# Causal mask of the maximum pass added by TensorE, block maxima of a bank taken in one VectorE operation

**Profiler page.** One profiled execution on the slowest core, in us unless ns is written; L12 is line 12 of the kernel. 1 busy time (PEld: TensorE's weight loads), 2 busy tenths in 40 slices (PEclk: granted clock), 3 DMA queues, 4 the chain that ended last, 5 costly groups with the idle time before them and its releaser, 6 DMA issues.

```text
span 947.6 us, 22944 instructions
## 1 busy us (share of the span) xinstructions
PE 871.3 (92%) x7495; PEld 621.9 (66%) x7495; DVE 758.6 (80%) x3072; ACT 697.9 (74%) x1540; POOL 693.8 (73%) x839
## 2 busy tenths in 40 slices
PE   2769999999999999999999999999999999999984
PEld 2656667666666666666676666666667676676653
DVE  4437889888888888988888888888888888898752
ACT  3334787777887887777788788777778878877663
POOL 7100887878888878887887888788788887888840
PEclk9875999999999999999999999999999999999987
DMA  5745555565556655556455655556555565555300
GB/s 164 259 106 135 116 124 118 128 141 124 118 118 139 141 123 118 119 134 140 113 126 120 141 135 125 118 118 139 134 120 118 127 141 132 117 121 124 75 7 12
DMA packets 84797, 116.70 MB, mean 123 GB/s; under 512 B 30852, under 2 KB 34500, under 8 KB 83908
## 3 DMA queue, kind: packets, MB, share of 16 engines
q1 hardware_dynamic: 84680, 115.25, 51.7%
HBM read 9.09 MB, written 4.26 MB: 14 GB/s over the span
## 4 chain that ended last, share of the span: by engine, by line
PE 74%; DVE 10%; ACT 7%; SPq 4%; DMA 2%; issue 2%; DVEq 0%; ACTq 0%
PE m_bank L852 18%; PE o_bank L887 15%; PE s_bank L870 15%; PE b_bank L953 6%; PE l_bank L900 6%; DVE unused L678 5%; PE a_bank L932 3%; PE b_bank L972 3%; SPq L364 3%; ACT inv_sum L539 2%; ACT log_sum L531 2%; DVE nm_parts L689 2%; DVE nm_parts L692 2%; ACT probs L491 2%; PE a_bank L921 2%
## 5 line engine op out<-in xcount | busy, mean ns | idle before, releaser
L678 DVE CUSTOM_DVE_ANT_0 unused<-m_bank,causal 128x512 bf16<-128x512 f32 (+3 forms) x1024 | 453.2, 484 | 88.0 <-PE m_bank L852 83.2
L491 ACT ACTIVATE probs<-s_bank 128x512 f32<-128x512 f32 x640 | 370.0, 597 | 83.1 <-PE s_bank L870 81.8
L419 POOL TENSOR_SCALAR_AFFINE_SELECT probs<-probs 128x640 f32<-128x640 f32 (+2 forms) x384 | 173.1, 482 | 199.9 <-ACT probs L491 198.9
L852 PE MATMUL m_bank<-stack 98*128 98x512 f32 (+3 forms) x1024 | 303.5, 359 | 15.5 <-DMA stack<-stack 7.9
L870 PE MATMUL s_bank<-stack 100*128 100x512 f32 (+3 forms) x1024 | 273.2, 329 | 22.1 <-ACT probs L491 21.8
L852 PEld LDWEIGHTS m_bank<-stack 98*128 98x128 f32 x1024 | 178.2, 194 | 152.2 <-issue 97.5
L304 POOL TENSOR_TENSOR tail<-probs 128x768 f32<-128x768 f32 x124 | 227.5, 1834 | 10.3
L870 PEld LDWEIGHTS s_bank<-stack 100*128 100x128 f32 x1024 | 185.1, 191 | 46.1 <-issue 29.0
L887 PE MATMUL o_bank<-probs,values 128*32 128x512 f32 (+3 forms) x2048 | 190.8, 445 | 1.9 <-DVE mixed L721 1.9
L307 POOL TENSOR_TENSOR tail<-tail,probs 128x512 f32<-128x512 f32 x124 | 159.3, 1284 | 9.7
L310 POOL TENSOR_TENSOR tail<-tail,probs 128x256 f32<-128x256 f32 x124 | 90.6, 731 | 9.7
(11 more groups left out here) (104 smaller groups left out, 1114.1 us busy)
## 6 DMA issues: line engine op xcount, KB each, us to landing
stack<-nat SPq DMA_DIRECT2D x768, 128.0 KB, 2.3
stack<-codes_scratch SPq DMA_DIRECT2D x3, 2048.0 KB, 9.5
out_dram<-out_sb SPq DMA_DIRECT2D x32, 128.0 KB, 2.3
probs<-codes_scratch SPq DMA_DIRECT2D x4, 256.0 KB, 6.1
probs<-codes_scratch SPq DMA_DIRECT2D x1, 1024.0 KB, 10.5
stack<-nm_rows SPq DMA_DIRECT2D x64, 16.0 KB
probs<-in_L_attn_Wq_dram SPq DMA_DIRECT2D x2, 64.0 KB, 4.5
probs<-in_L_attn_Wk_dram SPq DMA_DIRECT2D x2, 64.0 KB, 4.1
```

Of the source, the lines that this page charges most:

```text
L419: ins = pool.affine_select(out=part, in_=part, compare_op=ALU.is_ge, fill=0.0, base=0, pattern=[[0, width], [1, P]], channel_multiplier=-1)
L491: act.activation(probs[:, g, half, k, :], s_bank[idx % 2][:], ACT.Exp).then_inc(exp_done, 1)
L678: ins = dve.tensor_tensor_reduce(out=unused[:, r % 2, col:col + extent * P], in0=src[:, col:col + extent * P], in1=causal[:, SEQ - extent ...
L852: ins = pe.matmul(dst[:, col:col + extent * P], st[0:ALIBI_ROWS, 0, head, diag:diag + P], st[0:ALIBI_ROWS, 1, head, 0:extent * P], start=T ...
```

**Starting point.**

- time, median of 3 runs: 953.41 us (950.19 to 957.3)
- the profiled execution: its time, its span: 949.35 us, 947.6 us
- busy over the span: TensorE, VectorE, ScalarE, GpSimd: 92%, 80%, 74%, 73%
- busy from 100 to 900 us: TensorE, VectorE: 773.67 us, 686.86 us
- granted TensorE clock from 100 to 900 us: 1.00
- chain that ended last, by engine: TensorE 74%, VectorE 10%, ScalarE 7%
- matmuls of the maximum pass (L852): 1,024, 303.5 us busy
- masked maxima on VectorE (L678): 1,024, 453.2 us busy
- accumulator reads that follow them (L678): 1,024, 83.2 us busy

**Computes.**

```python
wei = jnp.einsum('bhtd,bhsd->bhts', q, k) * scale
rel = (pos[None, :] - pos[:, None]).astype(jnp.float32)
wei = wei + (ALIBI_SLOPES[:, None, None] * rel[None, :, :])[None]
causal = pos[None, :] <= pos[:, None]
wei = jnp.where(causal[None, None], wei, -jnp.inf)
wei = jax.nn.softmax(wei, axis=-1)
out = jnp.einsum('bhts,bhsd->bhtd', wei, v)
```

**Patch.** The mask of a 128 x 128 diagonal block becomes a bfloat16 matrix (0 or -1e38) of its own. In every step of the maximum pass TensorE first multiplies a bfloat16 identity with this matrix, repeated over the bank's diagonal blocks by a stride of zero, into those columns; the score matmuls accumulate on top. VectorE then takes the four 128-column maxima of the bank with one reduction, without a mask, into a small tile; after every tenth bank four small reductions combine them to the maxima of each query (`row_maxima`), ahead of the split.

```diff
-MASKED = -3.0e38
+MASKED = -1.0e38
-DVE_JOBS = [... (-8.5, "qk", 3), (10, "max", 0), (20, "max", 1), ...]
+DVE_JOBS = [... (-8.5, "qk", 3), (9.5, "rows", 0), (10, "max", 0), (19.5, "rows", 1), (20, "max", 1), ...]
+DIAGONAL_BLOCKS = [slice(3, 4), slice(2, 4), slice(3, 4), slice(2, 4), slice(1, 4, 2)]
-        causal = sb("causal", [P, SEQ], BF16)
+        causal = sb("causal", [P, P], BF16)
+        ident_bf = sb("ident_bf", [P, P], BF16)
+        block_max = [sb(f"block_max{g}", [P, 2, PAIR_BANKS, T]) for g in range(GROUPS)]
-        unused = sb("unused", [P, 2, SEQ], BF16)
...
 def maxima(row, r):
     dve.wait_ge(m_ready, STEPS * row.b + r + 1)
-    for hh, extent, col in bank_blocks(k):
-        ins = dve.tensor_tensor_reduce(out=unused[:, r % 2, col:col + extent * P],
-                                       in0=src[:, col:col + extent * P], in1=causal[:, SEQ - extent * P:SEQ],
-                                       scale=1.0, scalar=MASKED, op0=ALU.add, op1=ALU.max,
-                                       accum_out=row_max[g][:, 2 * half + hh, extent - 1:extent])
-    ins.then_inc(m_used, 1)
+    dve.tensor_reduce(block_max[g][:, half, k, :], src[:].rearrange("p (t n) -> p t n", t=T), AX_X,
+                      ALU.max).then_inc(m_used, 1)
+
+def row_maxima(row, d, g):
+    if row.has(d):
+        n = row.b + d
+        dve.wait_ge(m_used, STEPS * n + UNIT_BANKS * (g + 1))
+        rows = row_max[g][:].rearrange("p (i h) t -> p i h t", i=2)
+        for extent, part in ((4, block_max[g][:, :, 0:3:2, :]), (3, block_max[g][:, :, 1:4:2, 0:3]),
+                             (1, block_max[g][:, :, 1:4:2, 3:4]),
+                             (2, block_max[g][:, :, 4, :].rearrange("p i (h t) -> p i h t", h=2))):
+            ins = dve.tensor_reduce(rows[:, :, :, extent - 1], part, AX_X, ALU.max)
+        ins.then_inc(max_done, 1)
 
 def split_max(row, d, g):
-        dve.wait_ge(m_used, STEPS * n + UNIT_BANKS * (g + 1))
+        dve.wait_ge(max_done, 2 * n + g + 1)
...
 def max_scores(row, r):
     await_count(pe, m_used, STEPS * row.b + r - 1)
+    diagonals = dst[:].rearrange("p (t n) -> p t n", t=T)[:, DIAGONAL_BLOCKS[k], :]
+    pe.matmul(diagonals, ident_bf[:], causal[:, :].unsqueeze(1).broadcast_to([P, len(bank_blocks(k)), P]),
+              start=True, stop=False, skip_group_check=True)
     for hh, extent, col in bank_blocks(k):
         head, diag = g * HG + 2 * half + hh, (extent - 1) * P
         ins = pe.matmul(dst[:, col:col + extent * P], st[0:ALIBI_ROWS, 0, head, diag:diag + P],
-                        st[0:ALIBI_ROWS, 1, head, 0:extent * P], start=True, stop=True)
+                        st[0:ALIBI_ROWS, 1, head, 0:extent * P], start=False, stop=True,
+                        skip_group_check=True)
     ins.then_inc(m_ready, 1)
```

More of the change, by code:

```diff
@@ L53 @@
 DVE_JOBS = [(-28, "bn1", 0), (-27, "moments1", 0), (-25, "shift1", 0), (-18.5, "x", 0), (-16.5, "qk", 0),
-            (-14.5, "qk", 1), (-12.5, "qk", 2), (-8.5, "qk", 3), (10, "max", 0), (20, "max", 1),
+            (-14.5, "qk", 1), (-12.5, "qk", 2), (-8.5, "qk", 3), (9.5, "rows", 0), (10, "max", 0), (19.5, "rows", 1), (20, "max", 1),
             (22.5, "tails", 0), (26.5, "tails", 1), (31.5, "tails", 2), (37.5, "norm", 0), (38, "tails", 3),
@@ L192, in build @@
         m_used = sem("m_used")
+        max_done = sem("max_done")
         nm_high = sem("nm_high")
@@ L404, in _ @@
             step(pool.memset(causal[:], 0.0))
-            step(pool.affine_select(out=causal[:, SEQ - P:SEQ], in_=causal[:, SEQ - P:SEQ], compare_op=ALU.is_ge, fill=MASKED, base=0,
+            step(pool.affine_select(out=causal[:], in_=causal[:], compare_op=ALU.is_ge, fill=MASKED, base=0,
                                     pattern=[[-1, P]], channel_multiplier=1))
             step(pool.memset(ones[:], 1.0))
+            step(pool.tensor_copy(ident_bf[:], ident[:]))
             assert count[0] == CONST_STEPS
@@ L785, in last_tails @@
                     add_tails(dve, LAST, pair)
-            work = {"tails": last_tails, "shift1": shift_first, "shift2": shift_second, "bn1": first_statistics, "moments1": first_moments, "x": x_low, "qk": qk_low, "max": split_max, "norm": normalise,
+            work = {"tails": last_tails, "shift1": shift_first, "shift2": shift_second, "bn1": first_statistics, "moments1": first_moments, "x": x_low, "qk": qk_low, "rows": row_maxima, "max": split_max, "norm": normalise,
                     "y": residual, "bn2": second_statistics, "moments2": second_moments}
@@ L1000 @@
 LOADS = 6 + 4
-CONST_STEPS = 7
+CONST_STEPS = 8
 BIAS_STEPS = CONST_STEPS + 2 + 4 + 2 * H + 2 + 2 * H
```

**After the run.** The kernel now needs 3.0% more time.

The changed kernel takes 979.89 us (median of 4 runs, 978.58 to 980.87); the kernel before took 952.36 us beside it. The ratio is 1.0299, 95% interval 1.027 to 1.0328: 27.5 us slower. The profiled execution has a span of 976.9 us.

A forecast was written before the change was run, and what follows sets the result against it. The prediction took TensorE to set the pace (74% of the chain), VectorE close behind. 953 us plus 45 to 60 for TensorE, minus 5 to 10 of relief, gave about 1,000 us, range 968 to 1,032.

The forecast's parts named there:

- VectorE gains almost nothing: On VectorE's maxima: single reductions save 27 us over the kernel, the small reductions behind them give 26 to 51 us back.
- the small reductions: On VectorE behind the bank maxima: 256 combining reductions at 0.1 to 0.2 us each, 26 to 51 us.
- relief: Where TensorE visibly waits for VectorE's maxima, 45 us in all: 5 to 10 us of it counted as gained.
- 45 to 60 us for TensorE: On TensorE: 640 added mask matmuls and weight loads, about three quarters counted as path, 45 to 60 us slower.
- a full addition: On TensorE: masked columns cost 0.48 us per 1,024 in five banks, 61 us over 128 such sets.
- exposed weight loads: On TensorE, banks following the mix matmuls (values and their sums), already 0.43 us: identity loads not hidden, up to 20 us more.
- The new reductions lengthen the way to the split: On VectorE: the new reductions lengthen the way from the last bank to the split maxima; no separate size given.

The follow-up runs named there:

- VectorE's part alone: Changed kernel without the mask matmuls: one plain reduction per bank and the combining reductions stay, the maximum pass goes unmasked; 950.97 us, ratio 0.9994.
- TensorE's part alone: Kernel before with the mask matmul added to every bank, VectorE keeping its old masked maxima; 971.31 us, ratio 1.0192.

**Why the direction was right and TensorE's price too high.**

The main cause: the mask matmuls make TensorE, which sets the pace, slower. Added alone, with VectorE's old masked maxima kept, they cost 20 us (971.31 us against 951.5, ratio 1.0192, interval 1.0143 to 1.024). VectorE's part alone changes nothing (950.97 us, ratio 0.9994, interval 0.9971 to 1.0017). Together they cost 27.5 us (979.89 us, ratio 1.0299), 0.92 us in each batch row of 26.40 us.

- **"VectorE gains almost nothing": right.** The forecast read from start to next start that a plain reduction of 512 would cost as much as the masked one (0.62 us); it adds about 0.6 us. It put the small reductions at 26 to 51 us; they take 24 us (0.38 us for each of 64 groups). VectorE became 38 us less busy with its part alone. None of it reached the end, since TensorE's one wait for VectorE on the chain of a row runs through the last bank's maxima, the split of the negative maxima and the next bank's read; that stretch is 3.40 us before and 3.49 us with VectorE's part alone. Whether a cheaper reduction could have shortened it is open, as the long operations of the split end with operations of GpSimd (last section). So the 5 to 10 us that the forecast credited as relief were 0.
- **"45 to 60 us for TensorE": this step failed; the term was mis-sized.** The forecast took the columns as a full addition, 61 us, added up to 20 us for exposed weight loads, and counted three quarters of it. Measured was 20 us alone, 29 us on top of VectorE's part (979.89 less 950.97). Three things stood in its place.
 1. The columns are not the price. With the mask narrowed to 32 of 128 columns the row takes 27.30 us, with the full mask 27.32 us. A bank goes from 0.24 us to 0.35 to 0.37 us in both. The extra 0.11 us or so is, as these pieces fit together, the longer of two times: the mask's columns (0.06 us for one block, 0.11 us for two), and the load of the scores' weights, which the mask matmul is then too short to hide. A fixed price of one more instruction would fit the two widths as well, but with every mask matmul issued twice the second one added only its columns, 0.06 or 0.11 us.
 2. The forecast placed the exposed loads in the wrong banks. Where a bank follows the matmuls with the values or their sums, it took 0.43 us instead of 0.24 already, and takes 0.45 us with the mask: the mask goes into time that was lost there before. That this time was the exposed load of the scores' weights is a reading, not a test. With the mask kept on just those 7 of 20 banks the kernel takes 952.16 us, as without any. The 0.43 us that the forecast took as a sign of extra cost marked the places where the mask is nearly free.
 3. Once a row TensorE waited for VectorE, and three masks fall into that wait. The stretch takes 3.23 us with the mask matmuls alone and 3.40 us before. Once a row it also waits for ScalarE's exponentials, 0.64 us before, 0.50 us with the mask matmuls alone and 0.33 us with each of them issued twice; two masks fall into that stretch. With the seven banks of point 2 (two of which lie in these stretches) that leaves ten banks of 20 that pay, about 0.1 us each. By these pieces a row grows by some 0.8 to 0.9 us; it grew by 0.73 us with the mask matmuls alone. A second mask matmul in every bank, whose columns count behind the mix too (0.56 us for such a bank, 0.45 us with one mask), cost 1.42 us a row where the first cost 0.92 on top of VectorE's part.
- **"The new reductions lengthen the way to the split": right.** The whole change is 0.19 us a row slower than TensorE's part alone; without the combining reductions 0.15 us of that is gone. They show once a row at the bank behind the transpose of the negatives, whose mask takes 0.20 us on the chain with them and 0.06 us without, as TensorE waits for VectorE there. The total (977.89 us) has an interval too wide to show it.
- **The time.** The forecast of about 1,000 us was 20 us too high, within its range of 968 to 1,032 us. Two errors partly cancelled: TensorE's cost was counted 16 to 31 us too high, and a relief of 5 to 10 us was taken off that did not come.

VectorE's share of the chain, 10% before and 2% after, invites the story that the change took work off VectorE and paid for it on TensorE. The run with TensorE's part alone refutes it: there, too, the share is 2%, and VectorE still did the old work. A slower TensorE had taken VectorE off the chain.

The Trainium skill's page "TensorE: Matmul & The Clock Gate", section "LDWEIGHTS (loading the stationary operand)", prices a load at its number of columns divided by 1.2, in ns; for 128 columns that is an estimate of 107 ns. The trace agrees for the 32-bit score weights, with the 0.11 us by which a bank's step grew; the records of these loads are longer, 199 ns on average in the kernel after. The same page, section "Weight-path perf modes — Fast Weight Load (FWL) and DoubleRow", has loads of 128 non-FP32 weights go about twice as fast; the records agree in the ratio (102 ns for the bfloat16 identity against those 199 ns), and with each mask matmul issued twice a 0.06 us matmul was enough to hide the identity's load.

**What to carry to other kernels.**

Where TensorE alternates short matmuls with new weights, as here, price an added matmul by the longer of its columns and the next weight load that has to hide behind it, then look, bank by bank, at what stands in front: in this kernel it was nearly free where a bank had already lost time behind other work (0.02 us instead of 0.11), and where TensorE waited for another engine. A narrower operand gained nothing below that floor (32 columns cost as much as 128). Work taken from an engine that is 10% of the chain was worth nothing here, as it did not shorten the stretch in which that engine is waited for; find that stretch in the chain and see whether the change shortens it.

**What the hardware showed beyond expectation.**

A floor under a short matmul shows in the steps of the banks: 128 columns of mask and 32 columns of mask give the same 0.35 to 0.36 us for mask and scores. That it is the weight load of the scores is what fits all the runs; no run changed that load.

The two small VectorE operations of the split of the negative maxima vary widely, from 174 to 662 ns for the second one in the kernel before, though each handles 16 numbers on a partition. In the timeline of before the long ones end with a GpSimd operation (start us, us, engine, line, operation):

```profile
512.38 0.73 POOL L430 TENSOR_TENSOR h_bo<-h_all,bo_bc 128x256 f32<-128x256 f32 x1
...
512.48 0.65 DVE L692 SCALAR_TENSOR_TENSOR nm_parts<-row_max,nm_parts 128x16 fp32r<-128x16 f32 x1
```

They end at 513.11 and 513.13 us. In the kernel after it is the first one of the split that ends with this GpSimd operation (528.88 and 528.86 us). The same holds in every row between 160 and 790 us, in these two kernels and with either part alone: every operation of the split of 0.24 us or more ends 0.02 to 0.04 us behind an operation of GpSimd. With VectorE's part alone the combining reductions come 0.39 us in front of the first one, and it ends with GpSimd all the same, after 0.42 us instead of 0.65. That the one holds up the other was not tested; it lies on the stretch in which TensorE waits for VectorE, so it may be a reason why VectorE's saving did not shorten that stretch.
